# Splitting the later loads of x into three transfers of uneven rows

## What was changed

The first four pairs of x are loaded as before. Each of the last four is loaded in three transfers: partitions 0 to 111, and the remaining 16 partitions in two pieces of 9 and 7 rows for the fifth pair, 11 and 5 for the sixth, 13 and 3 for the seventh, 15 and 1 for the eighth. Each transfer has its own semaphore, and the transposes of a pair wait for all of them.

```diff
+    FIRST_IN_PIECES = 4
...
-        x_loaded = [sem(f"x_loaded{m}") for m in range(PAIRS)]
+        x_loaded = [[sem(f"x_loaded{m}_{i}") for i in range(3)] for m in range(PAIRS)]
...
+        def x_rows(m):
+
+            if m < FIRST_IN_PIECES:
+                return (slice(0, P),)
+            large = P - P // 8
+            middle = large + P // 8 - (2 * (PAIRS - m) - 1)
+            return slice(0, large), slice(large, middle), slice(middle, P)
+
...
         def load_x(eng, m):
-            eng.dma_start(x_sb[:, 2 * m:2 * m + 2].rearrange("p g j d -> p g (j d)"),
-                          x_dram[:, 2 * m:2 * m + 2]).then_inc(x_loaded[m], 16)
+            for rows, loaded in zip(x_rows(m), x_loaded[m]):
+                eng.dma_start(x_sb[rows, 2 * m:2 * m + 2].rearrange("p g j d -> p g (j d)"),
+                              x_dram[rows, 2 * m:2 * m + 2]).then_inc(loaded, 16)
...
-                        pe.wait_ge(x_loaded[m], 16)
+                        for loaded in x_loaded[m][:len(x_rows(m))]:
+                            pe.wait_ge(loaded, 16)
```

## What the kernel has to compute

```python
def reference(x, itok_B_0_63, L0_cond_W, L0_cond_b):
    selected_W = W[cat_ids]          # (64, 256, 256)
    selected_b = b[cat_ids]          # (64, 256)
    out = jnp.einsum('bsd,bdh->bsh', x, selected_W) + selected_b[:, None, :]
    return x + out
```

## The kernel as it stood

| | before |
|---|---|
| median of 3 runs | 56.19 us (56.03 to 56.49) |
| the profiled execution's own time | 55.84 us |
| its span in the trace | 54.1 us |
| TensorE busy | 46.8 us (86%) |
| VectorE busy | 33.0 us (61%) |
| bytes moved by DMA | 19.33 MB, mean 358 GB/s |
| load of one matrix, issue to landing (median) | 5.4 us |
| load of a pair of x, issue to landing (median) | 7.8 us |

### One profiled run, no edit

How to read it: one execution, slowest core, us unless ns; L and a number is a source line. 1 busy time by engine, 2 the same in 40 slices (tenths; PEclk the granted TensorE clock), 3 DMA queues, 4 the chain that set the end, 5 groups by cost and what they waited for, 6 DMA issues and landing times.

```text
span 54.1 us, 1828 instructions
## 1 busy us (share of the span) xinstructions
PE 46.8 (86%) x624; PEld 31.3 (58%) x624; DVE 33.0 (61%) x84; ACT 17.6 (33%) x23; POOL 12.8 (24%) x28
## 2 busy tenths in 40 slices
PE   2999995999999399959999999699999999999300
PEld 1665963675458177646467676467668966665000
DVE  3940988885875076727654767399785549637300
ACT  0090070009700843019401930293465045600000
POOL 5900000003500063005401630190633046000000
PEclk9999999999999999999999999999999999999998
DMA  0599999999999999999999999999999999999860
GB/s 0 114 374 383 349 377 390 382 385 399 391 396 367 394 374 386 386 396 376 385 388 386 386 386 405 411 388 399 389 411 405 388 415 383 403 406 388 318 226 15
DMA packets 10556, 19.33 MB, mean 358 GB/s; under 512 B 1010, under 2 KB 1330, under 8 KB 10546
## 3 DMA queue, kind: packets, MB, share of 16 engines
q1 hardware_dynamic: 10034, 18.35, 91.4%
q10 hardware_dynamic: 512, 0.85, 4.9%
HBM read 21.04 MB, written 4.19 MB: 467 GB/s over the span
## 4 chain that ended last, share of the span: by engine, by line
DMA 31%; SPq 29%; PE 19%; issue 10%; DVE 3%; DVEq 0%
DMA w_sb<-in_L_cond_W 29%; SPq L193 23%; PE out_ps L408 17%; SPq L147 4%; SPq L158 2%; DMA ids_row<-in_itok_B 2%; PE xt_ps L376 2%; DVE x_sb L348 1%; DVE w_sb L183 1%; DVE x_sb L352 1%; PE out_ps L396 1%; DVEq L183 0%; DVEq L182 0%
## 5 line engine op out<-in xcount | busy, mean ns | idle before, releaser
L408 PE MATMUL out_ps<-w_sb,xt_sb 128*32 128x256 f32 x512 | 29.8, 380 | 2.6 <-DMA w_sb<-in_L_cond_W 2.5
L408 PEld LDWEIGHTS out_ps<-w_sb,xt_sb 128*32 128x32 f32 x512 | 18.5, 109 | 11.7 <-issue 3.1
L183 POOL COPY w_sb<-w_sb x14 | 10.7, 769 | 32.5 <-DMA w_sb<-in_L_cond_W 32.0
L183 DVE COPY w_sb<-w_sb x28 | 14.0, 545 | 6.0 <-DMA w_sb<-in_L_cond_W 5.8
L348 DVE TENSOR_TENSOR x_sb<-out_ps,x_sb 128x512 f32<-128x512 f32 x15 | 10.3, 689 | 7.7 <-PE out_ps L408 7.2
L232 ACT ACTIVATE w_sb<-w_sb x14 | 8.8, 629 | 14.9 <-DMA w_sb<-in_L_cond_W 14.6
L232 ACT ACTIVATE xt_sb<-xt_ps 128x1024 f32<-128x1024 f32 x8 | 8.1, 1018 | 11.9 <-PE xt_ps L376 11.9
L376 PEld LDWEIGHTS xt_ps<-ident,x_sb 128*128 128x128 f32 x64 | 8.5, 209 | 3.0 <-issue 2.9
L376 PE MATMUL xt_ps<-ident,x_sb 128*128 128x128 f32 x64 | 10.1, 302 | 0.0
L419 PE MATMUL out_ps<-idle 128*128 128x256 bf16 x23 | 4.7, 374 | 1.1 <-DVE idle L273 1.1
L419 PEld LDWEIGHTS out_ps<-idle 128*128 128x128 bf16 x23 | 2.7, 128 | 2.2 <-DVE idle L273 1.1
(11 more groups left out here) (49 smaller groups left out, 10.8 us busy)
## 6 DMA issues: line engine op xcount, KB each, us to landing
w_sb<-in_L_cond_W SPq DMA_DIRECT2D x64, 256.0 KB, 5.4
x_sb<-in_x SPq DMA_DIRECT2D x6, 512.0 KB, 7.8
out<-x_sb SPq DMA_DIRECT2D x6, 512.0 KB, 7.7
x_sb<-in_x ACTq DMA_DIRECT2D x3, 256.0 KB, 3.9
out<-x_sb SPq DMA_DIRECT2D x3, 256.0 KB, 3.7
x_sb<-in_x SPq DMA_DIRECT2D x1, 256.0 KB, 3.2
out<-x_sb SPq DMA_DIRECT2D x2, 128.0 KB, 2.6
table<-in_L_cond_b ACTq DMA_DIRECT2D x1, 64.0 KB, 4.3
```

The costliest lines, as they stand in the source:

```text
L183: copy(slot(slots[2 * i + 1]), slot(slots[2 * i])).then_inc(w_copied[mine], 1)
L408: made = nc.tensor.matmul(rows_ps(g, j)[b * M:(b + 1) * M], xt_sb[:, g // 2 % XT_RING, g % 2, j, e, b * M:(b + 1) * M], matrix(g * G + b)[ ...
```

## Timing with the edit

Slower: a run takes 10.8% more time than it did.

The changed kernel takes 61.94 us (61.71 to 62.57) against 56.11 us beside it on the same chip. The ratio is 1.108 with a 95% interval of 1.103 to 1.113: 5.8 us slower.

The account below looks back on a forecast made before the run. It took full DMA engines and a nearly gapless TensorE as almost coinciding limits after 24 us. Crediting half of TensorE's 0.73 us idle time, 0.35 us, with added issues hidden, it predicted 55.85 us, range 55.1 to 56.6.

Parts of the forecast that it names:

- The limits, and the ceiling: After 24 us DMA engines are full; TensorE's remaining 0.73 us idle caps any gain from weights landing earlier.
- a row costs 0.165 us on any engine, however the rows are dealt: Loads of x: a 4 KB row at 24.8 GB/s per engine costs 0.165 us.
- The shift: Last four pairs of x: uneven pieces move four rows from last engine to first, shedding about 0.66 us; 0.35 us credited.
- The issue cost: SyncE's queue: eight more small issues cost 0.1 to 0.4 us each, 0.8 to 3.2 us in all, hidden by DMA backlog.
- The other side: Unhidden 0.4 us issues or an already late heavier engine delay weights, giving 57.2 us; slower by over 1%: chance 0.19.

## Looking back

### Why the prediction was wrong

**The main cause.** Cutting the loads of x by partitions slowed nearly all DMA packets around them, those of the weights too, and the kernel is bound by the DMA there. In the changed kernel 2 KB packets, which take 84 to 88 ns before, took up to 165 to 178 ns in the stretches after the first two of the four loads and up to 141 to 151 ns after the other two. The same 19.33 MB took an engine 55.4 us of packet time instead of 49.4, and the rate from 24 to 34 us fell from 390 to 254 GB/s. That the cut by partitions does it, and not the number of transfers, is shown by three kernels with two transfers for each of the four pairs: cut into 112 and 16 partitions the kernel took 61.18 us, cut into two halves of 64 partitions 65.08 us (63.19 in its quickest execution), and cut into the two groups, with all 128 partitions in each, 56.5 us, against 56.1 uncut.

Which side of the transfer matters is shown for 64 rows that were loaded in addition to each whole load. Written into partitions 0 to 63 they brought the rate down to 267 to 280 GB/s (65.05 us, 63.91 in the quickest execution); the same count into 32 to 95 left it at 385 to 395 (58.64 us, no more than the bytes cost); and source rows 0 to 63 written into partitions 32 to 95 gave 383 to 396 (58.49 us). So the destination decides there. That it also decides for the 112 rows and the small pieces of the changed kernel is carried over from this and was not run.

That the 16 engines hinder each other where they write is the reading that fits; which path they share is not seen in any run. The Trainium skill ("SBUF — State Buffer", section "Door 1: The DMA port swizzle") says that a partition's number picks one of 16 ports, that partitions 0 to 63 reach only 8 of them, and that a 1 MiB load of 64 such partitions runs at 196 GB/s where one of 128 runs at 328. By its formula partitions 32 to 95 reach all 16. The trace agrees with it for 64 rows: with two halves of 64 rows the kernel moved 207 to 211 GB/s in its slow stretches, and writing 32 to 95 cost no rate. But by the same formula partitions 0 to 111 reach all 16 ports too, so the count of ports alone does not explain the changed kernel; it would have to be which engine writes which port at a time, and no run shows that. The same skill ("DMA: Bandwidth & Descriptors", section "The descriptor swizzle") says that in a load of 128 partitions each engine writes one port of its own; the 384 to 399 GB/s that pairs split by group, over all 128 partitions, moved up to 35 us fit that.

**The limits, and the ceiling.** The prediction said that the DMA engines are full, that TensorE has 0.73 us of idle time left after 24 us, and that this bounds what earlier weights can bring. As a bound on a gain nothing speaks against it, but it bounds no loss. With a full DMA what is moved late is late at the end: 2,210 KB not moved between 24 and 50 us, at 390 GB/s, are 5.7 of the 5.8 us.

**The step that failed: a row costs 0.165 us on any engine, however the rows are dealt.** The prediction took 24.8 GB/s for each engine from whole loads and moved rows between engines at that price, so that the last engine would shed 0.66 us and the kernel gain 0.35. That rate belonged to transfers over all 128 partitions. A row is two packets of 2 KB: at 84 to 88 ns each that is 0.17 to 0.18 us, near the prediction's price, and at 165 to 178 ns it is 0.33 to 0.36 us, and the rows of the weights became dearer with it. With 112 rows and one even piece of 16, where no row moves from one engine to another if rows are dealt as the prediction supposed, the kernel still lost 5.1 us (61.18 us). The prediction counted bytes, rows and issues, and left out where the rows lie.

**The pieces themselves.** That the uneven pieces go to fewer engines is borne out: eight added transfers brought 65 small packets, where eight on 16 engines each would bring 128; four added transfers of 16 or 64 rows brought 64. The Trainium skill ("DMA: Bandwidth & Descriptors", section "Why a DMA increments its semaphore by 16 and not by 1") says that such a transfer uses the largest number of engines up to 16 that divides its slowest dimension longer than one, the lowest-numbered ones, and that each of those writes the semaphore. For the pieces that dimension is the rows; if for the piece of one row it is its two runs of 2 KB, the sum is 9+7+11+5+13+3+15+2 = 65, as in the trace. Which engines they were is not seen. The shift brought no gain that shows. Added beside whole loads the same pieces cost 3.0 us, of which 0.7 for their bytes, and beside the 112 rows two uneven pieces cost some 0.8 us more than one even piece.

**The issue cost.** Eight more issues were to cost 0.1 to 0.4 us each, 0.8 to 3.2 us on SyncE's queue, and to stay hidden. The four triple issues took 1.29 + 1.86 + 1.17 + 1.65 = 5.97 us where the single ones had taken 1.61, so 4.4 us more. That is above the range, and not only because the DMA was slow: with the pairs split by group, at full rate up to 35 us, four added issues took 2.0 us, 0.49 each. But those 2.0 us cost the kernel only 0.7%, so there they were hidden. In the changed kernel the DMA share read 1.05 to 1.07 in each stretch from 24 to 50 us, so its engines were not left without issued work either.

**The other side.** The strongest way to slower was put at 57.2 us, by issues that no backlog hides or by a heavier engine that was already late. The kernel became slower by five times as much, and for the most part by neither of the two: four added issues with the cut by groups cost 0.4 us, and with an even piece, which makes no engine heavier, 5.1 of the 5.8 us stayed.

### What to carry to other kernels

When a transfer is cut by partitions, ask first which partitions each cut writes; the count of rows and bytes doesn't price it. A cut by columns (here the two groups of a pair), with all 128 partitions in each transfer, cost 0.7% where a cut into two halves of partitions cost over 7 us. In a kernel that the DMA bounds, compare GB/s stretch by stretch and not the DMA share: the share read 1.05 to 1.07 in the slow stretches as in the quick ones, since the time of a packet counts as busy however long it takes.

### What the runs showed of the hardware that was not expected

- Ranges of 64 partitions are not alike: 64 extra rows written into 0 to 63 slowed everything (267 to 280 GB/s), into 32 to 95 nothing (385 to 395).
- The harm is not confined to the transfer that does it. From 24 to 28.5 us the changed kernel moved 223 GB/s, 1.0 MB in all, twice the 512 KB of the one pair, so the matrices around it were slowed as well. It does not outlive it: the pair's 112 rows landed at 29.0 us, and from 28.5 to 30.5 us the rate was 373 GB/s again.
- TensorE's clock fell behind one long wait for late weights and not behind another. With the small pieces beside whole loads TensorE stood idle for 1.68 us up to 36.48 us, the clock then went to 1.2 GHz (0.50 from 37 to 40 us), and 64 products that take 3.66 us took 5.35. In the changed kernel it stood idle for 1.85 us up to 27.48 us, and the clock stayed at 1.00.
